# Attention in a fused transformer block: q scaled by an eighth at its bias, and the row maximum negated where it is reduced

### Which function is being tuned?

```python
q = (x @ Wq + bq).reshape(b, s, 16, 64)
k = (x @ Wk + bk).reshape(b, s, 4, 64)
v = (x @ Wv + bv).reshape(b, s, 4, 64)
q = _rotary(q); k = _rotary(k)            # t * cos + t_rot * sin
logits = jnp.einsum('bqhgd,bkhd->bhgqk', qg, k) * (1.0 / jnp.sqrt(64))
logits = jnp.where(causal, logits, -1e30)
w = jax.nn.softmax(logits, axis=-1)
out = jnp.einsum('bhgqk,bkhd->bqhgd', w, v).reshape(b, s, 16 * 64)
return out @ Wo + bo
```

### What was edited?

The bias columns of q are multiplied by an eighth once, and the two operations that add the bias to q take a scale of an eighth as well, so the scores come out scaled and the exponential has no scale. The reduction to the row maximum negates its result and writes it as the exponential's bias; the operation that multiplied the maximum by minus an eighth, its tile and its two waits are gone.

```diff
@@ self_attention, ScalarE @@
+                if j == KV * HD // P:
+                    act.wait_ge(bq_scaled, 1)
+                scale = 1.0 if kind == "k" else ATT_SCALE
-                act.activation(m.qb[j % 2][:, :], ps[:, PROJ_BANK + j % 2, :], ACT.Identity, bias=m.wT[:, col:col + 1]).then_inc(biased, 1)
-                act.activation(m.qbh[j % 2][:, :], ps[:, PROJ_BANK + j % 2, :], ACT.Identity, bias=m.wT[:, col:col + 1]).then_inc(biased_hi, 1)
+                act.activation(m.qb[j % 2][:, :], ps[:, PROJ_BANK + j % 2, :], ACT.Identity, bias=m.wT[:, col:col + 1],
+                               scale=scale).then_inc(biased, 1)
+                act.activation(m.qbh[j % 2][:, :], ps[:, PROJ_BANK + j % 2, :], ACT.Identity, bias=m.wT[:, col:col + 1],
+                               scale=scale).then_inc(biased_hi, 1)
...
             act.activation(m.rot[:, :], m.const(C_ROT, P), ACT.Copy).then_inc(rot_made, 1)
+            act.activation(m.wT[:, R_BQ:R_BQ + QT], m.wT[:, R_BQ:R_BQ + QT], ACT.Copy, scale=ATT_SCALE).then_inc(bq_scaled, 1)
...
                     act.activation(m.ap[u % 2][:, i, col:col + w], ps[:, u % 2 * 2 + i, col:col + w], ACT.Exp,
-                                   scale=ATT_SCALE, bias=m.anb[:, u % 4, k:k + 1],
+                                   bias=m.anb[:, u % 4, k:k + 1],
@@ self_attention, VectorE @@
                 if u >= 4:
                     dve.wait_ge(exped, exps_through(u - 4))
-                    dve.wait_ge(bias_made, u - 3)
-                dve.tensor_reduce(m.amx[:, slot, 0:n].rearrange("p (b h) -> p b h", b=2), scores, AX, ALU.max).then_inc(maxed, 1)
-                dve.wait_ge(maxed, u + 1)
-                dve.tensor_scalar(m.anb[:, slot, 0:n], m.amx[:, slot, 0:n], -ATT_SCALE, None, ALU.mult).then_inc(bias_made, 1)
+                dve.tensor_reduce(m.anb[:, slot, 0:n].rearrange("p (b h) -> p b h", b=2), scores, AX, ALU.max,
+                                  negate=True).then_inc(bias_made, 1)
```

More of the change, by code:

```diff
@@ L115, in __init__ @@
         self.hc = small("hc_bar", [P, DC])
-        self.amx = small("att_max", [P, 4, 4])
         self.anb = small("att_bias", [P, 4, 4])
@@ L1012, in self_attention @@
     v_ps, v_made, v_pad = sem("v_projected"), sem("v_made"), sem("v_padded")
-    scored, masked, maxed, bias_made, exped = (sem(x) for x in (
-        "att_scored", "att_masked", "att_maxed", "att_bias_made", "att_exp_made"))
+    scored, masked, bias_made, exped, bq_scaled = (sem(x) for x in (
+        "att_scored", "att_masked", "att_bias_made", "att_exp_made", "bq_scaled"))
     turned, pt0, pt1, valued, inv, out_made = (sem(x) for x in (
```

### What does the profiler show before the change?

One profiled execution on the slowest core, in us unless ns is written; L12 is line 12 of the kernel. 1 busy time (PEld: TensorE's weight loads), 2 busy tenths in 40 slices (PEclk: granted clock), 3 DMA queues, 4 the chain that ended last, 5 costly groups with the idle time before them and its releaser, 6 DMA issues. The chain is left out here.

```text
span 856.3 us, 10858 instructions
## 1 busy us (share of the span) xinstructions
PE 796.4 (93%) x3894; PEld 663.0 (77%) x3894; DVE 545.7 (64%) x784; ACT 429.4 (50%) x715; POOL 348.8 (41%) x257
## 2 busy tenths in 40 slices
PE   4999999999999999999787587999999989999997
PEld 3887888888888887778675587988788768888785
DVE  5324444644454448977489989836365268999792
ACT  5446554555555547654355454632223236778470
POOL 1565444564457437972165995070000211113000
PEclk9999999999999999999999699999999989999999
DMA  8332232332333115420203200020024337999571
GB/s 329 102 96 74 93 92 90 99 98 99 99 98 99 50 50 222 172 99 1 99 1 119 77 2 1 1 100 0 1 99 148 117 129 271 370 359 371 217 278 50
DMA packets 22789, 104.29 MB, mean 122 GB/s; under 512 B 3024, under 2 KB 4304, under 8 KB 15312
## 3 DMA queue, kind: packets, MB, share of 16 engines
q1 hardware_dynamic: 22736, 103.59, 34.0%
HBM read 102.53 MB, written 1.05 MB: 121 GB/s over the span
## 5 line engine op out<-in xcount | busy, mean ns | idle before, releaser
L752 DVE TENSOR_TENSOR partial_max<-partial_max,banks 128x512 f32<-128x512 f32 x60 | 41.2, 687 | 147.1 <-PE banks L458 147.1
L683 POOL TENSOR_TENSOR ctxT_lo<-ctxT,ctxT_hi 128x512 fp32r<-128x512 f32 x64 | 82.8, 1294 | 89.9 <-ACT ctxT_hi L565 89.8
L994 DVE TENSOR_TENSOR piece_lo<-piece,piece_hi 128x2048 fp32r<-128x2048 f32 x48 | 111.6, 2358 | 10.1 <-ACT piece_hi L984 9.9
L683 POOL TENSOR_TENSOR ctx_lo<-ctx,ctx_hi 128x512 fp32r<-128x512 f32 x64 | 84.5, 1320 | 74.6 <-ACT ctx_hi L569 74.4
L456 PE MATMUL banks<-g_hi,ctxT_hi 128*128 128x512 f32 x256 | 100.8, 394 | 3.8 <-DVE g_lo L835 2.8
L501 PE MATMUL banks<-probsT_hi,ctx_hi 128*128 128x512 f32 x256 | 100.8, 394 | 0.6 <-issue 0.4
L457 PE MATMUL banks<-g_hi,ctxT_lo 128*128 128x512 f32 x256 | 100.1, 391 | 0.0
L458 PE MATMUL banks<-g_lo,ctxT_hi 128*128 128x512 f32 x256 | 100.1, 391 | 0.0
L503 PE MATMUL banks<-probsT_lo,ctx_hi 128*128 128x512 f32 x256 | 99.8, 390 | 0.0
L502 PE MATMUL banks<-probsT_hi,ctx_lo 128*128 128x512 f32 x256 | 99.7, 389 | 0.0
L984 ACT ACTIVATE piece_hi<-piece 128x2048 fp32r<-128x2048 f32 x48 | 90.0, 1916 | 2.5 <-DMA piece<-in_pieces 2.5
(11 more groups left out here) (252 smaller groups left out, 1912.4 us busy)
## 6 DMA issues: line engine op xcount, KB each, us to landing
piece<-in_pieces SPq DMA_DIRECT2D x54, 1024.0 KB, 4.9
ctxT<-in_ctxT SPq DMA_DIRECT2D x32, 512.0 KB, 3.6
ctx<-in_ctx SPq DMA_DIRECT2D x32, 512.0 KB, 3.2
w_qv<-in_W_qv SPq DMA_DIRECT2D x4, 1024.0 KB, 5.6
w_q<-in_Wq SPq DMA_DIRECT2D x1, 2048.0 KB, 8.1
w_o<-in_Wo SPq DMA_DIRECT2D x1, 2048.0 KB, 8.5
x_res<-in_x SPq DMA_DIRECT2D x2, 512.0 KB, 4.4
out<-x_res SPq DMA_DIRECT2D x4, 256.0 KB, 2.2
```

The source lines that it names most:

```text
L683: return pool.tensor_tensor(out, raw, hi.bitcast(F32), ALU.subtract)
L752: dve.tensor_tensor(part, part, ps[:, score_bank(n), :], ALU.max).then_inc(maxed, 1)
L994: eng.tensor_tensor(lo[:, :, :], raw[:, :, :], hi[:, :, :].bitcast(F32), ALU.subtract).then_inc(self.lo_made[n % self.SLOTS], 1)
```

### How long did it take before?

| | |
|---|---|
| median of 3 runs | 858.81 us (858.37 to 859.71) |
| profiled execution | 858.24 us, span 856.3 us |
| granted TensorE clock over the span | 0.978 |
| TensorE busy | 796.4 us (93%) |
| VectorE busy | 545.7 us (64%) |
| ScalarE busy | 429.4 us (50%) |
| GpSimd busy | 348.8 us (41%) |

### What was expected?

In attention VectorE was taken to set the pace while GpSimd works, TensorE afterwards. Third token tile, first eight units and q's scaling summed as 858.8 - 5.9 - 4.5 + 0.1 = 848.5 us, range 845.0 to 853.0.

### Did it help?

Run time went down by 1.6%.

The changed kernel took 844.3 us (median of 4 runs, 843.67 to 846.04) against 858.74 us before (4 runs, 858.37 to 859.71): a ratio of 0.9838, 95% interval 0.982 to 0.9855. The profiled execution has a span of 841.8 us; before it was 856.3 us.

A forecast was written before the change was run, and what follows sets the result against it.

The forecast's parts named there:

- The cost is a wait on GpSimd: Attention stage: the 24 TENSOR_SCALARs' 10.8 and 7.0 us are a wait on something GpSimd holds, not arithmetic.
- The prediction's rival: Attention: wait falls on VectorE's next operation or the negating reduction, ScalarE's addition delays projections: 859.5 us; within 0.2% given 0.06.
- The negating reduction costs as much as the plain one: Attention, row maximum on VectorE: the reduction reads PSUM and keeps its duration with the sign turned.
- Scaling q is free: q's bias: one ScalarE operation on 8 columns, about 0.2 us, mostly off the path; scale on bias operations free.
- While GpSimd works VectorE sets the pace, then TensorE: Attention: VectorE 95% busy, TensorE 82% while GpSimd works; afterwards TensorE sets the pace and the removal is worth nothing.
- The third token tile (units 8 to 15): Attention: six units take 17.5 us at a 2.92 us pitch instead of 23.4, so 5.9 us come back.
- The first eight units (the first two token tiles): Attention: of 7.0 us of TENSOR_SCALAR, 4.5 come back, as TensorE becomes the limit at a low clock after idling.
- The time before the attention stage: Ahead of about 470 us: the change acts in the attention stage, to 562 us; no separate gain counted before it.

### Why was the prediction right in its cause and wrong in its size?

The main cause of the measured 14.4 us is that the removed operation, a TENSOR_SCALAR on 2 or 4 fp32 elements per partition, from SBUF to SBUF, could not start while an instruction of GpSimd ran. It took 0.17 us with GpSimd at rest and up to 3.52 us otherwise, 17.8 us over 24 units, on an engine that set the pace while GpSimd worked. Of the 24, the 13 that began under an instruction of GpSimd ended within 0.1 us of that instruction's end. With the TENSOR_SCALAR alone put back, the rest of the change kept, the kernel took 858.56 us, the time of before; with a TENSOR_REDUCE of one element in its place, on the same tiles and semaphores, it took 846.25 us and none of the 24 took over 0.157 us. With GpSimd's 4.5 us subtractions cut in four and VectorE's program untouched, the longest TENSOR_SCALAR fell from 3.52 to 1.27 us and the time to 850.82 us.

The Trainium skill, "SBUF — State Buffer", section "SBUF: two separate sides", says that VectorE and GpSimd share one pair of ports under an exclusive lock, which the first to start holds for its whole instruction, and that a VectorE operation in a two-port mode needs that pair. The traces agree: with the operation put back, it ended within 0.04 us of GpSimd's instruction in both long cases (516.17 and 516.14, 524.76 and 524.72). "VectorE: DVE Perf Modes" in the Trainium skill, section "The perf-mode tier table", lists the fp32 `tensor_scalar` on SBUF at twice the plain rate and `tensor_reduce` at the plain rate only. If that faster mode is taken as a two-port one, the rule has the one wait and the other not. The traces agree: 3508 ns at most for the TENSOR_SCALAR, 157 ns for a TENSOR_REDUCE in its place.

Point by point:

- The cost is a wait on GpSimd: right. The prediction's rival, that the wait falls on VectorE's next operations once this one is gone, held once: in the first unit an addition of two SBUF tiles two operations further on took 1.55 us in place of 0.82, which used up the 0.70 us that the TENSOR_SCALAR had cost there. From the third unit on what follows reads PSUM or is a reciprocal; the copies kept 0.4 to 0.7 us and the reciprocals about 0.16.
- The negating reduction costs as much as the plain one: right, 1224 ns for both.
- Scaling q is free: right within the noise. With it kept and the TENSOR_SCALAR back, the ratio to before is 0.9995 (0.9985 to 1.0005), which leaves at most 1.3 us.
- While GpSimd works VectorE sets the pace, then TensorE, where nothing is gained: right. The fourth token tile, with GpSimd at rest, took 23.30 us before and 23.32 after.
- The third token tile (units 8 to 15): 5.9 us foreseen for six of its units, at a pace of 2.92 us a unit, taken from a single pitch (the time from one unit to the next). The eight gave 5.5 us (29.02 to 23.56). The cause was right, and the size came out close partly by luck: with TensorE busy throughout, the six pitches were 3.37, 3.36, 3.14, 2.69, 2.70 and 2.69 us, 17.95 in all against 17.5 foreseen. The 29.02 us are of one execution: with the TENSOR_SCALAR back the tile took 30.76 us, and there the clock fell after its 3.5 us wait, which it had not done in the kernel before.
- The first eight units (the first two token tiles): this is the step that failed. Of their 7.0 us of TENSOR_SCALAR the prediction let 4.5 come back, since TensorE would become the limit at a low clock. They gave 7.6 us (35.80 to 28.18), and with the operation put back in these units alone the kernel lost 8.45 us in the medians and 7.6 in these two tiles of the profiled execution. The first tile gave 1.9 us for 2.7 us of TENSOR_SCALAR, so there a discount was in place, but not for the reason given: the clock was low, 0.52, and TensorE busy for only 8.9 of 16.6 us. The second gave 5.7 us for 4.3 us. There TensorE did become the limit, busy for 11.26 of 11.59 us, but at a clock of 1.00. The low clock, 0.90 before, had followed a wait of 3.0 us and went with it: the tile's clock was 0.87 to 0.90 in all three kernels with that wait, and 1.00 in all three without. TensorE's busy time for the same 94 matmuls fell from 13.07 to 11.26 us. So in the second tile the discount had the wrong sign; how much of the 5.7 us is the clock's is not measured by itself.
- The time before the attention stage: taken as fixed. It was 1.5 us shorter in the changed kernel's profiled execution, where the granted clock from 415 to 420 us was 1.00 and not 0.66. The change has no part in it that shows: a kernel with the same program up to there had 0.69 and started the stage at 469.30 us, against 468.10. What lowers the clock in one execution and not in another stays open, and so does how much of the 14.4 us of the medians is this; the windows of the stage give 13.1 us to the change.

The sum by the windows is 1.9 + 5.7 + 5.5 = 13.1 us, to which 1.5 us ahead of the stage come; the prediction had 5.9 + 4.5 - 0.1 = 10.3 us. With the first eight units sized at 7.6 us it would have said 845.4 us; the rest to the measured 844.3 is of the size of the 1.5 us ahead of the stage.

### What carries over to other kernels?

When a tiny VectorE operation takes 0.17 us in one place and 3 us in another, suspect a wait inside its own duration, as here: no idle time shows it, so compare the minimum with the maximum of its group, and its end with the ends of GpSimd's instructions. Where it can't be merged away, write it in a form that doesn't wait (here a TENSOR_REDUCE over one element cost 0.16 us), or cut GpSimd's instructions short, as here the wait was at most one of them. Look also at what follows on VectorE: an operation of a kind that waits too takes the wait over, as the addition of two SBUF tiles did in the first unit. And when TensorE idles behind such a wait, count the stall and a lower clock that may follow it: in the second token tile removing 4.3 us of such operations returned 5.7 us.

### What was not expected?

- Cutting six 4.54 us GpSimd subtractions, and nothing else, made the kernel 8.1 us faster, though each grew to 4.99 us.
- A single stall can cost TensorE its clock, but need not. With the TENSOR_SCALAR in the first eight units alone, 2.31 us of work in 5 us was followed by a granted clock of 0.66 over the next 5 us. In the kernel before, 3.06 us of work in 5 us, around a 3.52 us wait, was followed by 1.00; with the TENSOR_SCALAR back in every unit, 2.65 us of work around the same wait was followed by 0.66. In the kernel with GpSimd's subtractions cut in four, where no wait was over 1.27 us, the clock stayed at 1.00 from 490 to 510 us.
- RECIPROCAL, also from SBUF to SBUF on 2 or 4 elements, never waited: 152 to 169 ns in all 24 units of the changed kernel, 15 of them entirely under a running instruction of GpSimd.
